# One block for six phases with semaphores that count on, and group 1 ahead of the scores of group 0 in each attention

**Trace summary.** One profiled execution on the slowest core, in us unless ns is written; L12 is line 12 of the kernel. 1 busy time (PEld: TensorE's weight loads), 2 busy tenths in 40 slices (PEclk: granted clock), 3 DMA queues, 4 the chain that ended last, 5 costly groups with the idle time before them and its releaser, 6 DMA issues.

```text
span 607.4 us, 13999 instructions
## 1 busy us (share of the span) xinstructions
PE 476.0 (78%) x3568; PEld 377.9 (62%) x3568; DVE 440.4 (73%) x1464; ACT 363.2 (60%) x1134; POOL 301.4 (50%) x306
## 2 busy tenths in 40 slices
PE   2589987389889934799999999578987639969990
PEld 2267665179889932365655666336866538969990
DVE  5379996528587852399999999639999533859692
ACT  1447665238688822576767775444875525869871
POOL 0322575613344441799898899023175560425442
PEclk9999999679999975699999999759999859999996
DMA  9800111273333114000000000000011245324210
GB/s 274 320 1 2 44 64 65 92 201 95 78 89 90 32 32 138 1 2 2 1 1 1 3 1 2 1 0 1 3 62 48 73 155 151 98 63 106 68 32 22
DMA packets 26876, 38.16 MB, mean 63 GB/s; under 512 B 4160, under 2 KB 22464, under 8 KB 26272
## 3 DMA queue, kind: packets, MB, share of 16 engines
q1 hardware_dynamic: 20800, 22.64, 13.2%
q0 software_dynamic: 5568, 13.64, 6.4%
q10 hardware_dynamic: 432, 0.99, 0.5%
HBM read 23.63 MB, written 16.69 MB: 66 GB/s over the span
## 4 chain that ended last, share of the span: by engine, by line
PE 30%; DVE 12%; issue 9%; ACT 5%; DMA 2%; ACTq 1%; SPq 1%; DVEq 1%; POOL 0%; POOLq 0%
PE e_h L851 4%; PE e_o L862 4%; PE la_bank_qkv L1219 3%; PE la_bank_sumB L1210 2%; PE la_bank_sumA L1210 2%; DVE a_prod L377 2%; DVE la_prod L1011 2%; PE la_bank_sumC L1210 2%; PE la_bank_cross L1246 2%; PE a_bank L650 1%; PE la_bank_out L1257 1%; PE a_bank L655 1%; DVE e_hb L878 1%; PE a_bank L710 1%; ACT la_rc L1145 1%
## 5 line engine op out<-in xcount | busy, mean ns | idle before, releaser
L349 POOL DMA_INDIRECT rows_sorted<-w_rows,a_where x64 | 62.2, 971 | 56.9 <-DVE a_where L503 42.2
L851 PE MATMUL e_h<-e_yT,e_w 128*128 128x128 f32 x624 | 83.2, 276 | 5.4 <-DVE e_hb L878 5.4
L862 PE MATMUL e_o<-w_w,e_hT 128*128 x624 | 82.6, 275 | 0.0
L851 PEld LDWEIGHTS e_h<-e_yT,e_w 128*128 128x128 f32 x624 | 75.8, 192 | 6.3 <-issue 6.2
L862 PEld LDWEIGHTS e_o<-w_w,e_hT 128*128 128x128 f32 x624 | 75.8, 192 | 0.0
L1096 POOL TENSOR_TENSOR la_kv<-la_relu,w_values 128x1152 f32<-128x1152 f32 x32 | 69.5, 2174 | 8.9 <-ACT la_relu L1163 8.9
L878 DVE TENSOR_TENSOR e_hb<-e_h,w_late 128x512 f32<-128x512 f32 x78 | 53.9, 691 | 22.9 <-PE e_h L851 22.7
L792 POOL DMA_INDIRECT out<-e_out,e_rows x39 | 37.4, 959 | 61.7 <-DVE e_out L914 60.8
L792 POOL DMA_INDIRECT rows_x<-e_out,e_rows x39 | 37.4, 959 | 61.4 <-DVE e_out L914 60.5
L335 POOL TENSOR_TENSOR w_rows<-a_n,w_wide 128x512 f32<-128x512 f32 x16 | 20.4, 1274 | 84.2 <-ACT a_n L562 84.0
L808 ACT ACTIVATE e_w<-w_w 128x512 f32 x78 | 48.0, 616 | 12.7 <-issue 11.5
(11 more groups left out here) (155 smaller groups left out, 1226.0 us busy)
## 6 DMA issues: line engine op xcount, KB each, us to landing
e_rows<-rows_sorted SPq DMA_DIRECT2D x78, 130.0 KB, 2.3
w_w<-in_w SPq DMA_DIRECT2D x2, 2048.0 KB, 13.1
rows_sorted<-in_tails SPq DMA_DIRECT2D x16, 130.0 KB, 3.4
w_rows<-in_x SPq DMA_DIRECT2D x8, 256.0 KB, 4.9
w_rows<-rows_x SPq DMA_DIRECT2D x8, 256.0 KB, 4.9
rows_sorted<-w_rows,a_where POOLq DMA_INDIRECT x64
rows_sorted<-in_tails SPq DMA_DIRECT2D x1, 910.0 KB, 6.0
rows_x<-e_out,e_rows POOLq DMA_INDIRECT x39, 2.3
```

The lines of the kernel that those rows point to most:

```text
L349: pool.indirect_dma_start(dram["sorted"], bass.IndirectOffsetOnAxis(ap=where[:, j * S + s:j * S + s + 1], axis=0), rows[:, s, j, :], None) ...
L851: last = pe.matmul(pH[u % 2][:, k * P:(k + 1) * P], w1[u % 2][:, k * P:(k + 1) * P], yT[u % 4][:, :], start=True, stop=True)
L862: last = pe.matmul(pO[u % 2][:, 0:D], hT[u % 2][:, k * P:(k + 1) * P], w["w2"][:, bass.ds(e * DF + k * D, D)], start=False, stop=(k == NC ...
```

**Timings so far.**

| | before |
|---|---|
| median of 3 runs | 609.9 us (609.62 to 610.15) |
| the profiled execution's own time | 609.58 us |
| its span in the profile | 607.4 us |
| TensorE matmul busy | 476.0 us (78%) |
| VectorE busy | 440.4 us (73%) |
| ScalarE busy | 363.2 us (60%) |
| GpSimd busy | 301.4 us (50%) |
| mean granted TensorE clock | 0.911 |
| experts' indirect write into the DRAM rows, issue to landing (median) | 2.3 us |

**Computes.**

```
x = x + 0.5 * ffn(layernorm(x))        # first attention, first experts
x = x + linear_attention(layernorm(x)) # relu(q), relu(k) with rotary angles, running sums over 1024 rows
x = x + 0.5 * ffn(layernorm(x))        # second attention, second experts

def ffn(x):                            # S = 4 sequences, B = 1024 positions, 4 heads of 32
    y = layer_norm(x + mha(x, Wqkv, bqkv, Wo, bo), g1, be1)   # softmax over the 4 sequences at a position
    return layer_norm(y + moe(y, Wg, W1, b1, W2, b2), g2, be2)

def moe(x):                            # 8 experts, each row goes to the one with the largest logit
    idx = argmax(x @ Wg.T)
    return relu(x @ W1[idx] + b1[idx]) @ W2[idx] + b2[idx]
```

**Patch.** All six phases stand in one block. The second attention and the second experts use the semaphores of the first ones, and wait for their counts plus what the first use has left on them. The linear attention's loads wait for the semaphores of the first experts' writes instead of for the end of a block. The block is opened without the drain of GpSimd, and the barrier behind the clearing of the semaphores is gone.

In the second step of both attentions each engine takes the first stages of group 1 ahead of the rest: normalise, turn and queries, then on TensorE the scores of group 0, then the keys of group 1, and on VectorE the products of group 1 ahead of the softmax of group 0.

In the load phase the constants come in two transfers, the identity and the head table first; the statistics of a group are aggregated right behind the group and not one group later; and the means of group 0 and 1 of the first attention are computed inside the loop over the loaded groups (behind groups 1 and 4) and not behind all of it. Scales and means are taken in the portions 0, 1, 2 to 3, 4 to 7 and not 0, 1, 2 to 7. Engines wait later for the weights (at the first queries) and GpSimd for the halved bias (at its first use).

```diff
-CONST_PARTS = [("ident", P), ("upto", P), ("before", P), ("ones", P), ("heads", S * 32), ("slot", SLOTS), ("rank", E),
+CONST_PARTS = [("ident", P), ("heads", S * 32), ("upto", P), ("before", P), ("ones", P), ("slot", SLOTS), ("rank", E),
...
+FIRST_WIDTH = P + S * 32
...
-def after(engine, semaphore, count):
-
-    if isinstance(count, int) and count <= 0:
-        return
-    engine.wait_ge(semaphore, count)
+def after(engine, sem, name, count):
+
+    if count > 0:
+        engine.wait_ge(*sem.at(name, count))
...
+    def at(self, name, count):
+
+        return self.of[name], self.before.get(name, 0) + count
+
+    def again(self, counts):
+
+        other = Names(None, "", "")
+        other.of, other.before = self.of, counts
+        return other
...
-    with nc.Block() as block:
+    with nc.Block(no_gpsimd_drain=True) as block:
...
-    nc.clear_and_free_semaphores([semaphore for phase in phases for semaphore in phase["sem"].of.values()])
-    nc.all_engine_barrier()
+    nc.clear_and_free_semaphores(list({semaphore.num: semaphore for phase in phases
+                                       for semaphore in phase["sem"].of.values()}.values()))
...
-            act.dma_start(w["const"][:, :], dram["const"]).then_inc(sem["const"], 16)
+            act.dma_start(w["const"][:, 0:FIRST_WIDTH], dram["const"][:, 0:FIRST_WIDTH]).then_inc(sem["first"], 16)
             act.dma_start(w["early"][:, :], dram["early"]).then_inc(sem["early"], 16)
             act.dma_start(w["wide"][:, :], dram["wide"].partition_broadcast(P)).then_inc(sem["wide"], 16)
+            act.dma_start(w["const"][:, FIRST_WIDTH:], dram["const"][:, FIRST_WIDTH:]).then_inc(sem["const"], 16)
...
-            for j in range(NJ + 1):
-                if j < NJ:
-                    dve.wait_ge(sem[f"x_loaded{j % 4}"], 16 * (j // 4 + 1))
-                    for s in range(S):
-                        g = s * NJ + j
-                        dve.bn_stats(stats[:, g * 6:(g + 1) * 6], x_all[:, s, j, :]).then_inc(sem["stats"], 1)
-                if j > 0:
-                    dve.wait_ge(sem["stats"], S * j)
-                for s in range(S if j > 0 else 0):
-                    g = s * NJ + j - 1
+            for j in range(NJ):
+                dve.wait_ge(*sem.at(f"x_loaded{j % 4}", 16 * (j // 4 + 1)))
+                for s in range(S):
+                    g = s * NJ + j
+                    dve.bn_stats(stats[:, g * 6:(g + 1) * 6], x_all[:, s, j, :]).then_inc(sem["stats"], 1)
+                dve.wait_ge(*sem.at("stats", S * (j + 1)))
+                for s in range(S):
+                    g = s * NJ + j
                     dve.bn_aggr(w["moments"][:, g * 2:(g + 1) * 2], stats[:, g * 6:(g + 1) * 6])\
                        .then_inc(sem["moments"], 1)
-            dve.wait_ge(sem["const"], 16)
-            dve.wait_ge(sem["wide"], 16)
+                if j in means_after:
+                    means_after[j](dve)
+            dve.wait_ge(*sem.at("const", 16))
+            dve.wait_ge(*sem.at("wide", 16))
...
+    PORTIONS = [(0, 1), (1, 2), (2, 4), (4, NJ)]
...
+    AT_STEP_1 = {ACT_ORDER[0]: [("normalise", 0), ("turned", 0), ("queries", 0)], DVE_ORDER[0]: [("products", 0)],
+                 PE_ORDER[0]: [("turn", 0), ("queries", 0), ("scores", 1), ("keys", 0)], POOL_ORDER[0]: []}
+
     def sequence(order):
 
         steps = NJ + max(lag for _, lag in order) + BEHIND
-        return [(name, i - lag) for i in range(steps) for name, lag in order if 0 <= i - lag < SCORED.get(name, NJ)]
+        second = AT_STEP_1[order[0]] + [entry for entry in order if entry not in AT_STEP_1[order[0]]]
+        return [(name, i - lag) for i in range(steps) for name, lag in (second if i == 1 else order)
+                if 0 <= i - lag < SCORED.get(name, NJ)]
...
+        def means(k):
+
+            def of(dve):
+                dve.wait_ge(*sem.at("scales", k + 1))
+                dve.scalar_tensor_tensor(spread(nmr, k), moment(0, k), -1.0, spread(rstd, k), ALU.mult, ALU.mult)\
+                   .then_inc(sem["means"], 1)
+            return of
...
-            means(0)
-            means(1)
+            for k in range(2):
+                if not means_there:
+                    means(k)(dve)
...
-                if j == 0:
-                    means(2)
+                if j in (0, 2):
+                    means(2 + j // 2)(dve)
...
         def sync(sp):
+            for semaphore, count in begun:
+                sp.wait_ge(semaphore, count)
             for g in range(BATCHES):
...
         def vector(dve):
+            dve.wait_ge(*sem.at("x_loaded0", 16))
             dve.memset(eps_la[:, :], EPS_LA).then_inc(sem["eps"], 1)
...
+            means_after.update({1: att1["means"](0), 4: att1["means"](1)})
...
+        in_one_block(nc, [loaded, att1, exp1, linear, att2, exp2])
```

More of the change, by code:

```diff
@@ L164, in _, with load_phase @@
                 phase["tensor"](pe)
-    nc.clear_and_free_semaphores([semaphore for phase in phases for semaphore in phase["sem"].of.values()])
-    nc.all_engine_barrier()
+    nc.clear_and_free_semaphores(list({semaphore.num: semaphore for phase in phases
+                                       for semaphore in phase["sem"].of.values()}.values()))
 def nothing(engine):
     return
-def load_phase(nc, c, w, dram):
+def load_phase(nc, c, w, dram, means_after):
     if True:
-        sem = Names(nc, "load", "x_loaded*4 const early wide be2h stats moments")
+        sem = Names(nc, "load", "x_loaded*4 first const early wide be2h stats moments")
         stats = w["stats"]
@@ L264, in bank @@
             return banks.enter_context(nc.psum_tensor(f"{tag}_{name}", [P, 512], F32))
-        sem = Names(nc, tag, "logs scales means n nb xb late tails nT nT_sb q k v q_sb products scoresT scoresT_sb "
+        sem = earlier or Names(nc, "att", "logs scales means n nb xb late tails nT nT_sb q k v q_sb products scoresT scoresT_sb "
                     "scores top shifted exps sums inv att weighted totals oT_sb proj r stats1 moments1 log1 rstd1 nmr1 "
@@ L303, in groups @@
         def groups(k):
[L304 removed]
+            return slice(*PORTIONS[k])
         def spread(tile, k):
@@ L338, in second @@
             def second(j, u, r):
-                pool.wait_ge(sem["n"], S * (j + 1))
+                for semaphore, count in begun["halved"] if j == 0 else []:
+                    pool.wait_ge(semaphore, count)
+                pool.wait_ge(*sem.at("n", S * (j + 1)))
                 pool.tensor_tensor(x_all[:, :, j, :], x_all[:, :, j, :], bcast_mid(w["be2h"][:, :], S), ALU.add)\
@@ L362, in vector @@
             dve.memset(zeros[:, :], 0.0).then_inc(sem["empty"], 1)
[L363 to L366, removed]
-            means(0)
-            means(1)
+            for k in range(2):
+                if not means_there:
+                    means(k)(dve)
             def products(j, u, r):
-                dve.wait_ge(sem["q_sb"], j + 1)
-                dve.wait_ge(sem["k"], j + 1)
-                after(dve, sem["scoresT"], j - 1)
+                dve.wait_ge(*sem.at("q_sb", j + 1))
+                dve.wait_ge(*sem.at("k", j + 1))
+                after(dve, sem, "scoresT", j - 1)
                 for s in range(S):
@@ L465, in rank @@
             def rank(j, u, r):
-                dve.wait_ge(sem["tied"], j + 1)
-                after(dve, sem["first"], j)
+                dve.wait_ge(*sem.at("tied", j + 1))
+                after(dve, sem, "first", j)
                 dve.tensor_tensor(ranked[:, :].rearrange(se, s=S), tied[:, :].rearrange(se, s=S), bcast_mid(c["rank"], S),
@@ L471, in highest_rank @@
             def highest_rank(j, u, r):
-                dve.wait_ge(sem["ranked"], j + 1)
-                after(dve, sem["chosen"], j)
+                dve.wait_ge(*sem.at("ranked", j + 1))
+                after(dve, sem, "chosen", j)
                 dve.tensor_reduce(first[:, :], ranked[:, :].rearrange(se, s=S), AX.X, ALU.max).then_inc(sem["first"], 1)
             def choose(j, u, r):
[L478 to L481, removed]
+                dve.wait_ge(*sem.at("first", j + 1))
+                after(dve, sem, "rank", j - 1)
+                after(dve, sem, "placed", j - 1)
+                after(dve, sem, "counts", j)
                 dve.tensor_tensor(chosen[u][:, E:].rearrange(se, s=S), bcast_mid(c["rank"], S), bcast_last(first[:, :], E),
@@ L556, in normalise @@
                     logs(0)
-                act.wait_ge(sem["means"], min(j, 2) + 1)
-                after(act, sem["nT"], j - 1)
-                after(act, sem["nb"], j - 1)
+                act.wait_ge(*sem.at("means", [0, 1, 2, 2, 3, 3, 3, 3][j] + 1))
+                after(act, sem, "nT", j - 1)
+                after(act, sem, "nb", j - 1)
                 for s in range(S):
@@ L572, in queries @@
             def queries(j, u, r):
-                act.wait_ge(sem["q"], j + 1)
-                after(act, sem["products"], S * (j - 1))
```

(93 more changed lines are left out.)

391 lines of the change are left out of this document (195 added, 196 removed).

**Predicted.** The prediction took a chain through several engines, not any engine's throughput, to bound the kernel where the change acts. Its five terms, 6.5, 3.5, 3.5, 6 and 2.5 us, sum to 22, all on the path: 588 us, between 582 and 594.

**Outcome.** The edit saved 3.8% of the run time.

The changed kernel takes 587.08 us (median of 4 runs, 584.79 to 589.07) against 610.02 us for the kernel before, run beside it: a ratio of 0.9616, 95% interval 0.9572 to 0.966. The profiled execution is the shortest of the four, 584.79 us with a span of 582.9 us, so its distance to the span before, 24.5 us, is somewhat larger than that of the medians, 22.9 us.

What follows compares the result with a forecast made beforehand.

Steps and rivals of the forecast that it cites:

- The start: Start of the first attention: means written inside the load loop bring the products of group 0 forward by 6.5 us.
- The seam: Between first experts and linear attention: loads wait for the write's landing alone, not drain, barriers and clearing; 6 us.
- The end: Behind the last write: clearing and a barrier stay, dropping the drain and the last barrier gives perhaps 2.5 us.
- The second step: Both attentions, products of group 0 to 1: group 1 turned early, group 0's softmax fits the lead; 3.5 us each.

**Why the time came out as forecast, and where the terms were wrong.**

The main cause of the 22.9 us is waiting that was taken away at three joints of the program, where the engines stood still: the start, the seam between the first experts and the linear attention, and the end. In the profiles they bring 6.9, 7.4 and 6.0 of 24.5 us. The reordering of the second step brings about 2 in the two profiled executions compared, and how much it brings moves with TensorE's clock.

1. **The start: forecast 6.5 us, measured 6.9.** Before, the scales of group 0 were ready at 9.78 us and VectorE wrote the means only behind the statistics of all eight groups, at 16.34. Inside the loop they stand at 7.15 and the products of group 0 begin 6.9 us earlier, at 17.06, as soon as VectorE is through with the loop; the forecast had it free for them at about 17. With the means put back behind the loop and all else changed, the products begin at 24.53 and the kernel takes 595.07 us. That is shown; that the first rows and the identity also land earlier does not bring it alone.

2. **The seam: forecast 6, measured 7.4.** The loads now wait for the semaphores of the writes: 2.40 us from the last write's issue, of which 2.26 are the write itself in the chain of waits. The Trainium skill, "DMA: Bandwidth & Descriptors", section "Two DMAs through the same engine are not ordered", calls the completion semaphore the order that a kernel has between two transfers. No run here tests that order itself; the trace shows its price, which is the landing alone. With two blocks and GpSimd's drain the loads come 8.98 us behind the issue, with two blocks and no drain 3.09. So the drain is 5.9 us of it, the block's end 0.7, and the remainder of 0.8 is left for clearing and the second barrier. The forecast was 1.4 short: it took the landing of 2.3 us off the time behind the end of the issue (222.72 us), but the 2.26 us in the trace after run from the issue's start, so the 0.95 us of the issue went off twice; and of the 6.5 that were left it counted 6.

3. **The end: forecast 2.5, measured 6.0.** This term was mis-sized. The step that failed is that clearing and a barrier, which stay, were taken for most of what lies behind the last landing. The drain is nearly all of it: in the kernel with two blocks the tail behind the last issue is 9.78 us with the drain and 3.95 without it, and the second barrier that the change also removes has at most the remaining 0.2.

4. **The second step: forecast 3.5 us in each attention, kept 1.6 and 0.4.** The way to the products of group 1 was foreseen: in the first attention 6.8 us instead of 10.3, where 6.6 were expected. In the second attention it is 8.1: the queries of group 1 stand ahead of the scores of group 0 on TensorE, and there the normalise comes only just before, so the scores begin at 385.48 us, 1.6 us behind the end of the products. The step that failed is that the softmax of group 0, moved behind the products of group 1, would fit into the time won. It does not: the products of group 2 follow those of group 1 after 9.2 and 9.1 us, where it was 7.4 before. With the old order put back alone, 17.68 and 17.69 us lie between the products of group 0 and of group 2, with the new one 16.05 and 17.26, and the kernel takes 590.53 us against 587.08, two times whose ratios to the kernel before overlap in their intervals.

5. **What takes the order's gain back is several waits on the late softmax of group 0, and taking a single one away did not bring it back.** At the upper clock level the distance from group 1 to group 2 is still 8.87 to 8.89 us, in four attentions: both with the throwaway matmuls, the second with the means put back, the first with two blocks and the drain. In three of them the turn of group 2 waits 1.1 us for ScalarE, in one 0.4: its normalise stands behind the exponent of group 0's softmax. With this normalise moved ahead, the turn does not wait, and the queries of group 2 wait instead, 0.73 and 0.54 us, behind TensorE's totals of group 0 (its matmuls on the weighted values), which need the same late softmax; the distance stays at 9.0. At the lower level the slower scores and turn hide most of these waits and are as long: filled with throwaway matmuls the scores fall to 1.08 us and the turn to 0.66, and the distance only to 8.9. Moving normalise and totals both was not tried; that it would bring the gain back is not shown.

6. **TensorE's clock moves this stretch by more than the order does.** The granted clock of the second attention of the changed kernel and of the first attention of the run with two blocks and the drain, both from the products of group 0 on (columns: stretch, its length, busy time with the count of instructions, granted clock, DMA share, GB/s; the first kernel's rows have the busy time of PE, PEld, DVE, ACT and POOL, the second's that of PE alone), and TensorE's scores of group 0 in the second:

```profile
383.00:387.00 4.00, 3.52 (x34) 1.88 (x34) 1.22 (x3) 1.11 (x2) 1.19 (x1) 0.50 0.00 0
387.00:391.00 4.00, 3.22 (x19) 1.71 (x11) 1.67 (x3) 0.55 (x2) 0.00 (x0) 0.76 0.00 0
391.00:395.00 4.00, 2.53 (x35) 2.10 (x36) 3.54 (x10) 2.37 (x8) 0.61 (x1) 0.66 0.00 0
```

```profile
17.00:21.00 4.00, 1.33 (x26) 1.00 0.96 387
21.00:25.00 4.00, 2.54 (x31) 1.00 1.01 434
```

```profile
20.40 1.08 PE L701 MATMUL a_bank<-a_prod,w_const 128*32 128x128 f32 x32 [2.67 <-DVE a_prod L402]
```

In the first, TensorE is at its lower level (0.50, 1.2 GHz), comes up, is idle for 1.98 us until the products of group 1 end, and runs the next scores in 1.89 us, lower again: 17.26 us from group 0 to group 2. In the second it is at its upper level (1.00, 2.4 GHz), which the 1.08 us of the scores of group 0 confirm: 13.89 us. The old order had 17.68 or 17.69 us all four times, and all four times the scores of group 0 took 1.94 us, the lower level. So the 3.8 us between 17.69 and 13.89 are order and clock together, and no run had the old order at the upper level there. One group later it had, in the kernel before:

```profile
37.15 1.08 PE L674 MATMUL a_bank<-a_prod,w_const 128*32 128x128 f32 x32 [1.37 <-DVE a_prod L377]
```

From the products of group 1 to those of group 2 the old order then took 7.36 us, and not the 10.33 from group 0 to group 1, for the same stages and the totals of group 0 besides. An estimate from this: at the upper level throughout the old order would need at most twice 7.36, or 14.7 us, and the new one, with 13.89 and 14.03, would be worth 0.7 to 0.8. So about 3 of the 10.3 us from which the forecast took 3.5 off were the lower clock, and where the new order ran at the lower level, or not throughout at the upper, 0.3 to 2.3 us were left against the 17.69 of before. Whether the new order itself helps to bring the clock up is not shown. The Trainium skill, "TensorE: Matmul & The Clock Gate", Part 1, names the same two levels and says that how many matmuls run at the lower one at a kernel's start differs between runs of the same kernel. The trace agrees: in three kernels with the same code up to there (the changed one, two blocks with and without the drain) the second step of the first attention took 16.05, 13.89 and 15.92 us, and the scores of group 0 in it 1.94, 1.08 and 1.08.

7. **The linear attention: not forecast, 2.3 us in the profiles.** From its first load to the second attention's products it is 168.11 us before and 165.78 after. The runs with other edits, which leave this phase alone, have 166.1 to 168.6. So this is the spread of single executions and not the change; the profiled execution of the changed kernel was also the shortest of four. Where another 0.6 us at the end of the first attention and in the first experts come from is not shown.

That the forecast of 588 us was met so closely is luck, because two errors cancel: about 5 us too much for the order of the second step, 5 us too little for the seam and the end. That the kernel became faster is not luck: the start, the seam and the end were forecast at 15 us and brought 20.

**What to carry to other kernels.**

Read the joints of a program first: the time from the last transfer's issue to the next phase's first one, less the landing, is what the joint costs, and it can go where the next phase waits for the transfer's own semaphore. A stage that is moved ahead on one engine pushes another back; follow the pushed one through every engine's fixed order to the next group before counting the gain. Before a gain on TensorE is read off a long stretch, compare its stages with the same ones in a short stretch: where they are slower, the length is the clock's and not the order's.

**What the runs showed of the hardware that was not expected.**

GpSimd's drain at the end of a block costs 5.8 to 5.9 us behind indirect writes, at the seam as at the end, while a block's end with its barrier costs 0.7.

The granted clock that the profile prints did not fit the durations early in the program. In the kernel before, the stretch from 28 to 32 us has it at 1.00 with hardly a transfer running, and the turn of group 1 there takes 1.12 us, against 0.66 for that of group 2 at 38.16 us; the duration is the safer reading. The windows row (columns: stretch, its length, busy time of PE, PEld, DVE, ACT and POOL, granted clock, DMA share, GB/s) and two rows of the timeline:

```profile
28.00:32.00 4.00, 3.53 (x21) 1.97 (x12) 1.04 (x5) 1.30 (x4) 0.00 (x0) 1.00 0.01 3
```

```profile
28.58 1.12 PE L644 MATMUL a_bank<-w_const,a_n 128*128 128x128 f32 x4
...
38.16 0.66 PE L644 MATMUL a_bank<-w_const,a_n 128*128 128x128 f32 x4
```
